# A table of routing entries laid out lane by lane in a decoder layer with a mixture of experts

## The chip, the cores and the metric

The kernel runs on one core of one Trainium2 chip. The metric is the device time of one execution in microseconds (us), median over runs.

## What is computed

One pre-norm decoder layer over x of 16 sequences x 256 tokens x 256 channels: single-head causal attention with ALiBi, cross-attention with 16 heads to a context of the same size, then a mixture of 8 experts of which each token takes 2. Cut to what matters here:

```
x = x + attn(layernorm(x))
x = x + cross_attn(layernorm(x), ctx)
h = layernorm(x)
p = softmax(h @ w_gate); top_v, top_i = top_k(p, 2); g = top_v / sum(top_v)
x = x + sum over the 2 chosen experts e of g[e] * (silu(h @ Wg[e]) * (h @ Wu[e])) @ w_down[e]
```

## The kernel before

The kernel is one program with an instruction stream for each engine, written out by hand: PE (TensorE), DVE (VectorE), ACT (ScalarE), POOL (GpSimd) and SP (SyncE, which only starts DMAs). Each stream is in order; semaphores tie them together.

**First stage, attention.** A pipelined loop of `iteration(b, ...)` works on four sequences at once: the front (norms, projections and causal attention, functions `f_...`) of sequence b+2, the maxima of the head scores (`h_max`) of b+1, the cross-attention of b, and the tail (output projection, third norm, gate, top-2, placing; functions `t_...`) of b-1. Tails run in iterations 1 to 14, so sequences 0 to 13 are placed there, and the last two are placed inside the expert stage. At the same time the expert weights are split into two halves of 16 bits and stored.

**Placing.** Each (token, choice) becomes an entry of 8 bytes, its row number and its gate. The entries lie in a table in HBM, `entries`, with a region of 4096 + 128 places for each of the 8 experts and 128 dummies, 33920 in all. `t_place` on DVE adds the rank of each token within its expert to the next free place of the region (`t_rank`, `t_pick`, `t_pos`) and casts the sum to an integer (`t_pos_i`, L1382). In the loop `t_next_row` and the last two `h_max` of the iteration come behind `t_pos_i` on DVE. POOL waits for `pos_sb` in `scatter` (L662 to L674) and starts four indirect DMAs (L672), each of which writes 128 entries to the places in one column of `pos_i`. They are the last work of POOL's iteration; the first of its next one is `xn_rest` (L679), which computes the low half `xn_h` of the next sequence's normalised input. PE waits for that half in `f_q1_rest` (L1780).

**Second stage, experts.** The table is read in slots of 128 entries of one expert. There are 71 slots in 4 streams. DVE works out a small table `slot_tab` (first entry, expert, whether the expert is new), for the first 16 slots after 13 sequences (`early_table`), for the rest after all 16 (`late_table`). SP reads the first entry of a slot from it and starts a DMA that brings the 128 entries to 128 partitions (`entries_at`, L534). DVE casts the row numbers (L1662), POOL gathers the rows with an indirect DMA (L756), PE transposes them, multiplies them with the gate, up and down weights of the expert, and POOL adds the results to the output with another indirect DMA (L766). In the steady part `entries_at` of a slot is started some 4 slots before `slot_rows` uses what it brings.

At the start `fill` (L1523 to L1526 on DVE, L726 on POOL) writes dummy row numbers, 4096 to 4223, over the whole table.

Of the kernel before, what the change touches and what calls it, by code (L numbers as in the profile page):

```python
# [28 lines left out]
I32 = mybir.dt.int32  # L29
U8 = mybir.dt.uint8  # L30
ALU = mybir.AluOpType
# [4 lines left out]
P = 128  # L36
NT = S // P
# [3 lines left out]
E, F, TOPK = 8, 1024, 2  # L41
# [8 lines left out]
SLOT = 128  # L50
STREAMS = 4
EARLY = 16
# [4 lines left out]
TABLE = GROUPS * STREAMS  # L57
# [3 lines left out]
REGION = B * S + SLOT  # L61
DUMMY = E * REGION
ENTRIES = DUMMY + SLOT
FP = 4
ROW, GATE = range(2)
FC = F // P
# [10 lines left out]
def decoder_layer(nc, x, ctx, mask, w_qk, w_v, slope, wq, wk, wv, wfc, w_gate, w_gu, w_down, out):  # L77
    with ExitStack() as stack:
        def sb(name, shape, dt=F32):
            return stack.enter_context(nc.sbuf_tensor(name, shape, dt))  # L80
# [3 lines left out]
        def ab(name, shape, dt=F32):  # L84
            return attention.enter_context(nc.sbuf_tensor(name, shape, dt))
# [11 lines left out]

        entries = nc.dram_tensor("entries", [ENTRIES, 2], F32, kind="Internal").ap()
        normed = nc.dram_tensor("normed", [B * S + SLOT, D], F32, kind="Internal").ap()
# [56 lines left out]
        rank = sb("rank", [P, NT, E])  # L156
        onehot_pos = sb("onehot_pos", [P, NT, TOPK, E])
        pos_f = sb("pos_f", [P, NT * TOPK])
        pos_i = sb("pos_i", [P, 2, NT * TOPK], U32)
        entry = sb("entry", [P, 2, NT * TOPK, 2])  # L160
        next_row = sb("next_row", [P, E])
# [21 lines left out]
        slot_r1 = sb("slot_r1", [1, TABLE])  # L183
        slot_r2 = sb("slot_r2", [1, TABLE])
        slot_tab = sb("slot_tab", [1, 3, TABLE], I32)

        slot_entry = sb("slot_entry", [P, TABLE, 2])
# [12 lines left out]

        fill_i = ab("fill_i", [P, ENTRIES // P], I32)
        fill = ab("fill", [P, ENTRIES // P, 2])
        alibi = ab("alibi", [P, P + S])
# [51 lines left out]
        act_t = sb("act_t", [P, 2, 2 * SLOT])  # L255
        act_hi = sb("act_hi", [P, FP, 2 * SLOT], F16)
        act_lo = sb("act_lo", [P, FP, 2 * SLOT], F16)
        y_sb = sb("y_sb", [P, STREAMS, D])
# [14 lines left out]
        def bank_v(n):  # L273
# [39 lines left out]
        chosen_sb, rank_ps, place_step, rank_sb, entry_sb, pos_sb = map(  # L313
            sem, "chosen_sb rank_ps place_step rank_sb entry_sb pos_sb".split())
# [4 lines left out]
        slot_step, table_sb, fill_step = map(sem, "slot_step table_sb fill_step".split())  # L319
        entry_in, row_sb, place_sb, y_out = sems("entry_in", STREAMS), sem("row_sb"), sem("place_sb"), sem("y_out")  # L320
# [14 lines left out]
        ROW_SETS = 2 * 3 + 1  # L335
        LN_STEPS = 2
        GATE_STEPS = 13
        PLACE_STEPS = 3

        def attention_loop(eng, first_fronts, iteration):  # L340

# [27 lines left out]
        def _(sp):  # L369
# [159 lines left out]
            attention_loop(sp, first_fronts, iteration)  # L529


            def entries_at(s, j):
                row = sp.value_load(slot_tab[0:1, 0, bass.ds(s, 1)], min_val=0, max_val=DUMMY)
                sp.dma_start(slot_entry[:, bass.ds(s, 1)], entries[bass.ds(row, SLOT)].rearrange("(t p) w -> p t w", p=P)  # L534
                             ).then_inc(entry_in[j], 16)

            def expert(s):
                return sp.value_load(slot_tab[0:1, 1, bass.ds(s, 1)], min_val=0, max_val=E - 1)
# [37 lines left out]
            def slot(s, j, weights, ahead):  # L576

                if weights:
                    e, new = expert(s + STREAMS), other(s + STREAMS)
                    sp.wait_ge(gu_ps, FP * s + FP)  # L580
                    load_gate_up(e, j, new)
# [20 lines left out]
        def _(pool):  # L602
# [15 lines left out]
            def rsqrt_norm2(n):  # L618
# [9 lines left out]
                           allow_small_or_imprecise_dtypes=True).then_inc(pool_const, 1)  # L628
            nc.gpsimd.iota(ids[:], pattern=[[S, B], [P, NT], [0, TOPK]], base=0, channel_multiplier=1,
                           allow_small_or_imprecise_dtypes=True).then_inc(pool_const, 1)  # L630
            nc.gpsimd.iota(fill_i[:], pattern=[[1, ENTRIES // P]], base=0, channel_multiplier=ENTRIES // P
                           ).then_inc(pool_const, 1)
            early, late = EARLY // STREAMS, LATE // STREAMS
            for to, stride in ((slot_id, EARLY_STRIDE), (slot_order, early)):
                nc.gpsimd.iota(to[:, 0:EARLY].rearrange("a (i j) -> a i j", j=STREAMS),
                               pattern=[[1, early], [stride, STREAMS]], base=0, channel_multiplier=0,
                               allow_small_or_imprecise_dtypes=True).then_inc(pool_const, 1)
                nc.gpsimd.iota(to[:, EARLY:TABLE].rearrange("a (i j) -> a i j", j=STREAMS),
                               pattern=[[1, late], [late, STREAMS]], base=0, channel_multiplier=0,
# [8 lines left out]
                                    pattern=[[-1, P]], channel_multiplier=1).then_inc(pool_const, 1)  # L648
            nc.gpsimd.affine_select(out=tri[:], in_=tri[:], compare_op=ALU.is_gt, fill=0.0, base=0,
                                    pattern=[[1, P]], channel_multiplier=-1).then_inc(pool_const, 1)  # L650
# [4 lines left out]
                                    pattern=[[-1, P]], channel_multiplier=1).then_inc(pool_const, 1)  # L655
            nc.gpsimd.affine_select(out=alibi[:, P:P + S], in_=alibi[:, P:P + S], compare_op=ALU.is_ge, fill=NEG,
                                    base=P, pattern=[[-1, S]], channel_multiplier=1).then_inc(pool_const, 1)
# [64 lines left out]
                    scatter(b - 1, 1 - p, h)  # L722

            FILL = 16
            pool.wait_ge(fill_step, 3)
            nc.gpsimd.dma_start(entries.rearrange("(p j) w -> p j w", p=P), fill[:]).then_inc(scattered[1], FILL)  # L726
            def first_fronts():
                xn_rest(0)
# [89 lines left out]
        def _(act):  # L818
# [219 lines left out]
            def act_round(s, f):  # L1038
                act.wait_ge(act_sb, FP * s + f + 1)
                if not isinstance(s, int) or s > 0:  # L1040
                    if f < FP - 1:
                        act.wait_ge(act_used, (FP - 1) * (s - 1) + f + 1)
                    else:
# [69 lines left out]
        def _(vec):  # L1113
# [249 lines left out]
            def t_next_row(c):  # L1363
                vec.wait_ge(place_step, PLACE_STEPS * c + 1)
                nc.vector.tensor_tensor(next_row[:], next_row[:], tail[:, NT * E:(NT + 1) * E], ALU.add
                                        ).then_inc(rank_sb, 1)

            def t_pick(c):
                vec.wait_ge(place_step, PLACE_STEPS * c + 1)
                for t in range(NT):  # L1370
# [8 lines left out]

            def t_pos_i(c, p):  # L1380
                vec.wait_ge(place_step, PLACE_STEPS * c + 3)
                nc.vector.tensor_copy(pos_i[:, p], pos_f[:]).then_inc(pos_sb, 1)  # L1382

            def t_place(c, p):
                t_rank(c)
# [135 lines left out]
            nc.vector.tensor_copy(next_row[:], region0[:])  # L1521

            nc.vector.memset(fill[:], 0.0).then_inc(fill_step, 1)  # L1523
            nc.vector.tensor_scalar(fill_i[:], fill_i[:], SLOT - 1, None, ALU.bitwise_and).then_inc(fill_step, 1)
            vec.wait_ge(fill_step, 2)
            nc.vector.tensor_scalar(fill[:, :, ROW], fill_i[:], float(B * S), None, ALU.add  # L1526
                                    ).then_inc(fill_step, 1)
            vec.wait_ge(pool_const, 17)
# [37 lines left out]
            def then(ins):  # L1566
                step[0] += 1
                ins.then_inc(slot_step, 1)
                vec.wait_ge(slot_step, step[0])
# [36 lines left out]
            def early_table(part):  # L1606
                if part == 0:
                    count_rows(EARLY_TOKENS)
                    slots_of(0)
                    ends_of(slots_f, 0, EARLY)  # L1610
                if part == 1:

                    then(nc.vector.tensor_reduce(early_past[:, 1:E + 1], past[:, 0:EARLY].rearrange("a k e -> a e k"),
                                                 AX.X, ALU.add))
                    then(nc.vector.tensor_tensor(early_used[:, 0:E], early_past[:, 0:E], early_past[:, 1:E + 1],
                                                 ALU.subtract))
                    then(nc.vector.tensor_scalar(jump_use[:], early_used[:, 0:E], -1.0, None, ALU.mult))
                    jumps(EARLY)
                if part == 2:
                    experts(0, EARLY)  # L1620
                    slot_firsts(0, EARLY)
                    then(nc.vector.tensor_copy(slot_tab[:, 0, 0:EARLY], slot_r1[:, 0:EARLY]))
                    nc.vector.memset(slot_tab[:, 2, 0:STREAMS], 1)
                    nc.vector.tensor_tensor(slot_tab[:, 2, STREAMS:EARLY], slot_ec[:, STREAMS:EARLY],
                                            slot_ec[:, 0:EARLY - STREAMS], ALU.not_equal).then_inc(table_sb, 1)

            def late_table(part):
                if part == 0:
                    count_rows(B)
                    slots_of(SLOT - 1)  # L1630
                if part == 1:
                    then(nc.vector.tensor_tensor(slots_left[:], slots_f[:], early_used[:, 0:E], ALU.subtract))
                    ends_of(slots_left, EARLY, LATE)
                    then(nc.vector.tensor_tensor(jump_use[:], early_used[:, 1:E + 1], slots_f[:], ALU.subtract))
                if part == 2:
                    jumps(LATE)
                    experts(EARLY, LATE)
                if part == 3:
                    slot_firsts(EARLY, LATE)
                    then(nc.vector.scalar_tensor_tensor(  # L1640
                        slot_r2[:, EARLY:TABLE], early_used[:, 0:1].to_broadcast([1, LATE]), float(SLOT),
                        slot_r1[:, EARLY:TABLE], ALU.mult, ALU.add))
                    then(nc.vector.tensor_scalar(slot_tab[:, 0, EARLY:TABLE], slot_r2[:, EARLY:TABLE], float(DUMMY), None,
                                                 ALU.min))
                    nc.vector.tensor_tensor(slot_tab[:, 2, EARLY:TABLE], slot_ec[:, EARLY:TABLE],
                                            slot_ec[:, EARLY - STREAMS:TABLE - STREAMS], ALU.not_equal
                                            ).then_inc(table_sb, 1)
# [639 lines left out]
```

## Time and profile before

| | |
|---|---|
| median of 3 runs | 1111.97 us (1109.94 to 1113.19) |
| profiled execution, its own time | 1111.15 us |
| span of the profile | 1109.4 us |
| around the span | 1.75 us |
| PE busy | 1054.3 us, 95% of the span |
| DVE, ACT, POOL busy | 654.0, 656.1, 525.1 us |
| DMA | 142.76 MB, mean 129 GB/s |

The span runs from the first to the last instruction. The first stage ends at about 500 us, the rest is the expert stage. Engines overlap, so an engine's busy share tells little by itself: what counts at any moment is which wait ended last. Times in the rows below are counted from the start of the span.

### The profile page before, as it was taken

How to read it: one execution, taken by the hardware profiler on the slowest of the kernel's cores; microseconds unless marked ns; L12 is line 12 of the kernel's file. 1: busy time of each engine (PE TensorE's matmuls, PEld its weight loads, DVE VectorE, ACT ScalarE, POOL GpSimd, SP SyncE). 2: the span in 40 equal slices, each digit the busy share in tenths (PEclk: the TensorE clock that was granted, in tenths of full speed). 3: DMA queues.
4: the chain of work that ended last, by engine and by line, in shares of the span. 5: the costliest groups of instructions: out<-in, count | busy, mean ns of one | idle time of the engine just before them, and what ended most of it. 6: DMA issues, size and time to landing. Idle time of an engine off the chain costs nothing.

```text
span 1109.4 us, 37008 instructions
## 1 busy us (share of the span) xinstructions
PE 1054.3 (95%) x12828; PEld 896.1 (81%) x12828; DVE 654.0 (59%) x2156; ACT 656.1 (59%) x1446; POOL 525.1 (47%) x565
## 2 busy tenths in 40 slices
PE   5789999999999999889999999999999999999996
PEld 4556777777777767547989999999999999999995
DVE  6667777777777777754464444444444444444442
ACT  7589988888888888555433443444444344434342
POOL 7566777777777776332253232323333333323332
PEclk9899999999999999889999999999999999999998
DMA  7755555555555553268222451294121211238211
GB/s 237 220 179 176 175 165 171 168 171 178 172 173 179 182 170 116 90 209 311 44 36 41 142 147 33 33 379 136 29 38 29 33 33 29 38 104 293 38 29 20
DMA packets 91672, 142.76 MB, mean 129 GB/s; under 512 B 20961, under 2 KB 69537, under 8 KB 88289
## 3 DMA queue, kind: packets, MB, share of 16 engines
q1 hardware_dynamic: 75790, 122.95, 33.3%
q0 software_dynamic: 15808, 19.09, 10.2%
q8 instruction: 31, 0.51, 0.2%
q14 instruction: 25, 0.20, 0.1%
q10 hardware_dynamic: 18, 0.01, 0.0%
HBM read 268.13 MB, written 43.47 MB: 281 GB/s over the span
## 4 chain that ended last, share of the span: by engine, by line
PE 74%; DVE 8%; issue 6%; POOL 5%; ACT 3%; DMA 2%; SPq 2%; DVEq 0%; POOLq 0%; ACTq 0%
PE front L2174 17%; PE t_ring L2174 16%; PE s_ring L2192 8%; PE pv L2192 8%; PE pv L1948 4%; PE t_ring L1933 3%; PE s_ring L1915 3%; POOL entries L672 3%; PE front L1780 3%; DVE nmax L1207 2%; PE tail L1789 2%; PE front L1789 2%; PE s_ring L1767 2%; PE front L1853 2%; POOL xn_h L679 1%
## 5 line engine op out<-in xcount | busy, mean ns | idle before, releaser
L766 POOL DMA_INDIRECT out<-y_sb,place_i x71 | 111.9, 1576 | 320.4 <-DVE y_sb L1676 126.3
L2174 PE MATMUL front<-rows_hi,wgu_sb 128*128 128x128 f16 x2272 | 213.5, 219 | 0.0
L2174 PE MATMUL t_ring<-rows_hi,wgu_sb 128*128 128x128 f16 x2272 | 213.4, 219 | 0.0
L1207 DVE TENSOR_REDUCE nmax<-s_ring 128x2 f32<-128x512 f32 x256 | 170.1, 684 | 71.5 <-PE s_ring L1915 70.1
L2174 PE MATMUL front<-rows_lo,wgu_sb 128*128 128x128 f16 x1136 | 197.6, 219 | 0.0
L2174 PE MATMUL t_ring<-rows_lo,wgu_sb 128*128 128x128 f16 x1136 | 197.6, 219 | 0.0
L908 ACT ACTIVATE probs_t<-t_ring,mask_bias 128x512 f32<-128x512 f32 x256 | 170.8, 700 | 21.5 <-PE t_ring L1933 13.0
L2174 PEld LDWEIGHTS front<-rows_hi,wgu_sb 128*128 128x128 f16 x2272 | 180.5, 98 | 2.4 <-issue 0.8
L2174 PEld LDWEIGHTS t_ring<-rows_hi,wgu_sb 128*128 128x128 f16 x2272 | 180.5, 98 | 1.6
L1070 ACT ACTIVATE silu_g<-t_ring 128x256 f32<-128x256 f32 x142 | 54.6, 385 | 166.1 <-PE t_ring L2174 166.1
L1070 ACT ACTIVATE silu_g<-front 128x256 f32<-128x256 f32 x142 | 54.4, 384 | 163.1 <-PE front L2174 163.1
L1707 DVE SCALAR_TENSOR_TENSOR act_t<-t_ring,silu_g 128x256 f32<-128x256 f32 x142 | 60.2, 424 | 150.6 <-ACT silu_g L1070 150.6
L1707 DVE SCALAR_TENSOR_TENSOR act_t<-front,silu_g 128x256 f32<-128x256 f32 x142 | 60.2, 425 | 142.5 <-ACT silu_g L1070 142.4
L697 POOL TENSOR_TENSOR w_halves<-w_scaled,w_halves 128x256 f16<-128x256 f32 x192 | 124.3, 679 | 20.1 <-ACT w_scaled L937 20.0
L820 ACT ACTIVATE act_hi<-act_t 128x256 f16<-128x256 f32 x284 | 116.4, 410 | 17.8 <-DVE act_t L1707 17.8
L2192 PE MATMUL s_ring<-wd_sb,act_hi 128*128 128x256 f16 x576 | 117.8, 273 | 3.7 <-DVE act_lo L1656 3.7
L756 POOL DMA_INDIRECT rows<-normed,row_i x72 | 73.5, 1020 | 99.9 <-DVE row_i L1662 78.4
L1656 DVE TENSOR_TENSOR act_lo<-act_t,act_hi 128x256 f16<-128x256 f32 x284 | 118.3, 416 | 0.2 <-ACT act_hi L820 0.2
L2192 PE MATMUL pv<-wd_sb,act_hi 128*128 128x256 f16 x560 | 114.6, 273 | 0.0
L2174 PEld LDWEIGHTS t_ring<-rows_lo,wgu_sb 128*128 128x128 f16 x1136 | 111.1, 98 | 1.6
L2174 PEld LDWEIGHTS front<-rows_lo,wgu_sb 128*128 128x128 f16 x1136 | 111.2, 98 | 1.6
L1933 PE MATMUL t_ring<-q_stack,k_stack 128*128 128x256 f16 x512 | 99.5, 279 | 4.2 <-DMA q_stack<-nmax_t 2.0
(263 smaller groups left out, 2123.6 us busy)
## 6 DMA issues: line engine op xcount, KB each, us to landing
wgu_sb<-gu_split SPq DMA_DIRECT2D x71, 2048.0 KB
wd_sb<-down_split SPq DMA_DIRECT2D x71, 1024.0 KB
w_piece<-in_w_gu SPq DMA_DIRECT2D x32, 512.0 KB, 5.5
gu_split<-w_halves SPq DMA_DIRECT2D x32, 512.0 KB, 3.8
w_piece<-in_w_down SPq DMA_DIRECT2D x16, 512.0 KB, 6.5
down_split<-w_halves SPq DMA_DIRECT2D x16, 512.0 KB, 4.3
x_in<-in_x SPq DMA_DIRECT2D x16, 256.0 KB, 2.8
ctx_in<-in_ctx SPq DMA_DIRECT2D x16, 256.0 KB, 3.1
```

Of the source, the lines that this page charges most:

```text
L697: o = nc.gpsimd.tensor_tensor(w_halves[:, i, 1, c:c + LOCKED], w_scaled[:, i, c:c + LOCKED], w_halves[:, i, 0, c:c + LOCKED], ALU.subtract)
L756: nc.gpsimd.indirect_dma_start(out=rows[:, j], out_offset=None, in_=normed[0:known], in_offset=bass.IndirectOffsetOnAxis(ap=row_i[:, j:j + ...
L766: nc.gpsimd.indirect_dma_start(out=out, out_offset=bass.IndirectOffsetOnAxis(ap=place_i[:, j:j + 1], axis=0), in_=y_sb[:, j], in_offset=No ...
L820: return nc.scalar.activation(to, frm, ACT.Copy)
L908: nc.scalar.activation(probs_t[:, g % 2, r], t_ring[r][:].rearrange("p (j q) -> p j q", j=2), ACT.Exp, bias=mask_bias[:, g % 2, bass.ds(b, ...
L1070: nc.scalar.activation(silu_g[:, f % 2], gu_ring[f][:, 0:2 * SLOT], ACT.Silu, scale=1 / (WSCALE * RSCALE)).then_inc(silu_sb, 1)
L1207: nc.vector.tensor_reduce(nmax[:, n // HJ, :, n % HJ], s_ring[n % 2][:].rearrange("p (r k) -> p r k", r=2), AX.X, ALU.max, negate=True).th ...
L1656: nc.vector.tensor_tensor(act_lo[:, f], act_t[:, f % 2], act_hi[:, f], ALU.subtract).then_inc(alo_sb, 1)
L1707: nc.vector.scalar_tensor_tensor(act_t[:, f % 2], gu_ring[f][:, 2 * SLOT:4 * SLOT], ASCALE / (WSCALE * RSCALE), silu_g[:, f % 2], ALU.mult ...
L1933: o = nc.tensor.matmul(t_ring[r][:, jj * S:(jj + 1) * S], k_stack[:, p, r, 2 * jp + jj, kt * P:(kt + 1) * P], q_stack[:, p, 2 * jp + jj], ...
L2174: o = nc.tensor.matmul(gu_ring[f][:, part * SLOT:(part + 1) * SLOT], wgu_sb[j][:, w, at:at + P], r[:, j % 2, c], start=(i == 0), stop=(i = ...
L2192: o = nc.tensor.matmul(down_banks[j % 2][:, 0:D], a[:, f, k * SLOT:(k + 1) * SLOT], wd_sb[j][:, w, tile_ * D:(tile_ + 1) * D], start=(tile ...
```

## The change

The place of an entry in the table is changed. Where entry n stood at position n, it now stands at position (n mod 128) x 265 + n / 128 (whole part): lane n mod 128 holds 265 entries, one of each block of 128. By the numbers in the code, entries that follow each other then lie 265 x 8 = 2120 bytes apart. Three instructions are added to `t_pos_i`, which work that position out: the cast to an integer, the lane by a bitwise and, n + lane x (128 x 265 - 1), and the division by 128 together with the cast to the index. All four wait for the one before. `slot_tab` holds block numbers in place of entry numbers, with the division put into instructions that were there. The read of a slot takes one entry of each lane. The fill needs one instruction less, because all entries of a lane take the same dummy.

```diff
+BLOCKS = ENTRIES // SLOT
...
+        lane_i = sb("lane_i", [P, 2, NT * TOPK], I32)
+        at_f = sb("at_f", [P, NT * TOPK])
...
-        PLACE_STEPS = 3
+        PLACE_STEPS = 6
...
+            lanes = entries.rearrange("(p t) w -> p t w", p=P)
+
             def entries_at(s, j):
-                row = sp.value_load(slot_tab[0:1, 0, bass.ds(s, 1)], min_val=0, max_val=DUMMY)
-                sp.dma_start(slot_entry[:, bass.ds(s, 1)], entries[bass.ds(row, SLOT)].rearrange("(t p) w -> p t w", p=P)
-                             ).then_inc(entry_in[j], 16)
+                block_ = sp.value_load(slot_tab[0:1, 0, bass.ds(s, 1)], min_val=0, max_val=BLOCKS - 1)
+                sp.dma_start(slot_entry[:, bass.ds(s, 1)], lanes[:, bass.ds(block_, 1)]).then_inc(entry_in[j], 16)
...
-            nc.gpsimd.iota(fill_i[:], pattern=[[1, ENTRIES // P]], base=0, channel_multiplier=ENTRIES // P
+            nc.gpsimd.iota(fill_i[:], pattern=[[0, BLOCKS]], base=0, channel_multiplier=1
...
-            pool.wait_ge(fill_step, 3)
+            pool.wait_ge(fill_step, 2)
...
             def t_pos_i(c, p):
                 vec.wait_ge(place_step, PLACE_STEPS * c + 3)
-                nc.vector.tensor_copy(pos_i[:, p], pos_f[:]).then_inc(pos_sb, 1)
+                nc.vector.tensor_copy(lane_i[:, 0], pos_f[:]).then_inc(place_step, 1)
+                vec.wait_ge(place_step, PLACE_STEPS * c + 4)
+                nc.vector.tensor_scalar(lane_i[:, 1], lane_i[:, 0], SLOT - 1, None, ALU.bitwise_and).then_inc(place_step, 1)
+                vec.wait_ge(place_step, PLACE_STEPS * c + 5)
+                nc.vector.scalar_tensor_tensor(at_f[:], lane_i[:, 1], float(SLOT * BLOCKS - 1), pos_f[:], ALU.mult, ALU.add
+                                               ).then_inc(place_step, 1)
+                vec.wait_ge(place_step, PLACE_STEPS * c + 6)
+                nc.vector.tensor_scalar(pos_i[:, p], at_f[:], 1 / SLOT, None, ALU.mult).then_inc(pos_sb, 1)
...
-            nc.vector.tensor_scalar(fill_i[:], fill_i[:], SLOT - 1, None, ALU.bitwise_and).then_inc(fill_step, 1)
-            vec.wait_ge(fill_step, 2)
+            vec.wait_ge(fill_step, 1)
...
-                    then(nc.vector.tensor_copy(slot_tab[:, 0, 0:EARLY], slot_r1[:, 0:EARLY]))
+                    then(nc.vector.tensor_scalar(slot_tab[:, 0, 0:EARLY], slot_r1[:, 0:EARLY], 1 / SLOT, None, ALU.mult))
...
-                    then(nc.vector.tensor_scalar(slot_tab[:, 0, EARLY:TABLE], slot_r2[:, EARLY:TABLE], float(DUMMY), None,
-                                                 ALU.min))
+                    then(nc.vector.tensor_scalar(slot_tab[:, 0, EARLY:TABLE], slot_r2[:, EARLY:TABLE], float(DUMMY),
+                                                 1 / SLOT, ALU.min, ALU.mult))
```

## Rows read from the trace of the kernel before

**Rows 1.** The page, part 1: busy time, share and instructions of each engine.

```profile
PE 1054.3 (95%) x12828; PEld 896.1 (81%) x12828; DVE 654.0 (59%) x2156; ACT 656.1 (59%) x1446; POOL 525.1 (47%) x565
```

**Rows 2.** Windows, one iteration of the loop: length, busy time per engine, clock, DMA.

```profile
268.06:296.68 28.62, 27.98 (x260) 20.37 (x261) 22.01 (x76) 25.28 (x48) 20.84 (x25) 1.00 0.54 175
```

**Rows 3.** Chain that ended last, the same iteration: start, length, engine and line.

```profile
283.35 0.18 DVE pos_i L1382
...
283.56 0.77 issue
...
289.25 1.17 POOL xn_h L679
...
290.47 1.05 PE front L1780 x8
```

**Rows 4.** Timeline of PE, same iteration: start, length, operation [idle before, releaser].

```profile
285.47 0.38 PE L1767 MATMUL s_ring<-ident,nmax 128*16 128x128 f32 x2
...
290.47 1.05 PE L1780 MATMUL front<-xn_h,w_split 128*128 128x256 f16 x8 [0.33 <-POOL xn_h L679]
```

**Rows 5.** Waits of PE's weight loads, 86 to 460 us: total, times, longest.

```profile
PEld front L1780 <- POOL xn_h L679: 7.2, 13, 0.7
```

**Rows 6.** Timeline of DVE around the cast, same iteration.

```profile
283.13 0.19 DVE L1377 TENSOR_REDUCE pos_f<-onehot_pos 128x4 f32<-128x32 f32 x1
283.35 0.17 DVE L1382 CAST pos_i<-pos_f 128x4 uint32<-128x4 f32 x1
283.43 0.16 DVE L1365 TENSOR_TENSOR next_row<-next_row,tail 128x8 f32<-128x8 f32 x1
283.50 1.28 DVE L1207 TENSOR_REDUCE nmax<-s_ring 128x2 f32<-128x512 f32 x2
```

**Rows 7.** Timeline of DVE, expert stage: slots 0 and 5, with the late table.

```profile
514.81 0.42 DVE L1707 SCALAR_TENSOR_TENSOR act_t<-t_ring,silu_g 128x256 f32<-128x256 f32 x1 [0.88 <-ACT silu_g L1070]
...
561.17 0.42 DVE L1707 SCALAR_TENSOR_TENSOR act_t<-t_ring,silu_g 128x256 f32<-128x256 f32 x1 [0.33 <-ACT silu_g L1070]
...
562.41 0.16 DVE L1580 TENSOR_SCALAR slots_i<-count_i 1x8 int32<-1x8 int32 x1
562.60 0.16 DVE L1582 CAST slots_f<-slots_i 1x8 f32<-1x8 int32 x1
563.22 0.42 DVE L1707 SCALAR_TENSOR_TENSOR act_t<-t_ring,silu_g 128x256 f32<-128x256 f32 x1 [0.46 <-ACT silu_g L1070]
```

**Rows 8.** Timeline of POOL: a scatter in the loop, the first gathers after it.

```profile
285.71 0.97 POOL L672 DMA_INDIRECT entries<-entry,pos_i  x1 [0.31 <-issue]
...
487.21 1.04 POOL L756 DMA_INDIRECT rows<-normed,row_i  x1 [18.29 <-DVE row_i L1662]
488.55 0.98 POOL L756 DMA_INDIRECT rows<-normed,row_i  x1 [0.31 <-issue]
```

**Rows 9.** Timeline of DVE, last maxima between the stages.

```profile
484.29 1.88 DVE L1207 TENSOR_REDUCE nmax<-s_ring 128x2 f32<-128x512 f32 x3
486.09 0.32 DVE L1662 CAST row_i<-slot_entry 128x1 uint32<-128x1 f32 x4
```

**Rows 10.** Timeline of PE at the same place.

```profile
486.23 0.60 PE L1767 MATMUL s_ring<-ident,nmax 128*16 128x128 f32 x2 [0.80 <-DVE nmax L1207]
```

**Rows 11.** Chain that ended last, the first 60 us.

```profile
14.59 0.16 DVE fill_i L1524
```

**Rows 12.** Timeline of SP's queue in the loop iteration.

```profile
288.29 0.60 SPq L453 DMA_DIRECT2D q_stack<-q_lo  x1
```

**Rows 13.** DMA from 284 to 290 us: queue, packets, MB, share of 16 engines.

```profile
q0 software_dynamic: 96, 0.00, 1.3%
```

**Rows 14.** DMA issues of the whole span: issues, KB each, median us to landing.

```profile
slot_entry<-entries SPq DMA_DIRECT2D x72, 1.0 KB, 1.7
```

**Rows 15.** Windows, columns as in rows 2: expert stage, and between the stages.

```profile
550.00:553.00 3.00, 2.14 (x32) 1.91 (x31) 1.00 (x3) 2.83 (x7) 0.00 (x0) 1.00 0.02 0
...
488.00:494.00 6.00, 4.59 (x23) 2.60 (x25) 0.99 (x5) 2.73 (x5) 4.89 (x6) 0.50 0.67 187
```

## Prediction

> **What bounds the kernel now.** I read the page first: PE is busy 95% of the span [rows 1], so whatever makes PE stand still is paid in full, and little else is. Then the windows, one iteration of the attention loop at a time: an iteration takes 28.6 us, PE is busy for 27.98 of them at full clock, and every other engine has room [rows 2]. The 0.64 us in which PE stands are therefore the only place where the loop is bound by something else. The chain of waits says by what [rows 3]. It runs from the cast of the positions on DVE, `pos_i`, through a fixed 0.77 us ahead of POOL's first scatter, through four scatters, through `xn_h`, the first work of POOL's next iteration, into PE's `f_q1_rest`. PE's timeline shows the same from the other side: idle for 0.33 us at 290.47, released by `xn_h` [rows 4]. This is no accident of one iteration: PE's weight loads wait 13 times for `xn_h` between 86 and 460 us, 7.2 us in all [rows 5]. (13, because the first `xn_h` of the stretch has no scatter ahead of it.) So the chain is a loop that closes on itself once in an iteration: PE hands its scores to DVE, DVE places the tokens, POOL scatters, POOL makes `xn_h`, PE goes on. Its length is the period of the loop. The change puts three instructions into it.
>
> **What one added instruction costs.** On DVE `pos_i` starts 0.22 us after `pos_f`, on which it depends, and lasts 0.17 [rows 6]. A chain of tiny dependent operations on one partition, which holds a cast and an integer operation, runs at 0.19 from start to start [rows 7]. The three new ones are of the same kind (4 elements in each of 128 partitions, each waiting for the one before), so I take 0.20 each, 0.60 in all; the ends are 3 x 0.19 = 0.57 and 3 x 0.22 = 0.66. The old cast becomes the first of the four and costs what it did.
>
> A rule of the Trainium skill speaks for less. "VectorE: DVE Perf Modes", section "The DRAIN you can't avoid", says that a semaphore after each of a row of copies costs nothing over one after the last. By that rule the three would cost what operations without a wait cost; the trace disagrees for operations this short.
>
> In the rows, `next_row`, which waits for nothing new, starts 0.08 after `pos_i`, against the 0.22 of the dependent step [rows 6]. What the smaller figure would make of the time is the first rival.
>
> **In the loop.** Places are worked out in iterations 1 to 13. Scatters of iterations 1 to 12 are followed by an `xn_h` in the next iteration; that is 12 times. PE stands there already, so nothing covers the delay: 12 x 0.60 = 7.2 us (6.8 to 7.9). In the thirteenth no `xn_h` follows; I cost it at nothing, covered by POOL's wait for the output projection's input.
>
> What stands behind the three on DVE is late by 0.6 too: `next_row`, the last two maxima and `q_lo`. The maxima end at 283.50 + 1.28 = 284.78 [rows 6], and PE transposes them at 285.47 [rows 4]: 0.69 of cover for 0.60. If the cover were gone, PE would come later to a place where it waits for `xn_h` anyway (0.33 now, 0.33 + 0.60 then), so it would still cost nothing. `q_lo` is shipped by SP at 288.29, as the last of a row of DMAs [rows 12], over 2 us after it would be ready. On POOL nothing behind `xn_h` can set a new bound, since all that waits for it on PE lies behind the same wait.
>
> **Between the stages and after.** The fourteenth placing lies ahead of the last three maxima on DVE [rows 9], and PE waits 0.80 for these [rows 10]: no cover, +0.6. The first gather hangs on `row_i` right behind them and moves along. In the expert stage there are two more placings. In slot 0 DVE idles 0.88 behind the placing: covered. In slot 5 it idles 0.33 at the next product and 0.46 two products later [rows 7]: the product is 0.27 late, the next gap takes that up, PE works from four banks in turn and does not wait there: nothing, at most 0.3. Range for the whole part: 0.5 to 1.3.
>
> **At the start.** One bitwise and over 265 elements goes. It stands in the chain ahead of the fill, POOL and `xn_h` with 0.16 us [rows 11]; with its hand-over -0.2.
>
> **Scatters and reads.** What the new layout does to the DMAs themselves is worth nothing here. The scatter's packets take 1.3% of 16 engines in 6 us, 1.25 us over 96 packets or 13 ns each [rows 13]. Who waits for a scatter to land? POOL, one iteration later; SP, before the first reads, when the slot table on DVE comes later; and again at slot 8. None of them appears as a wait. The read of a slot lands in 1.7 us [rows 14], some four slots before it is used. It moves 8 bytes to each of 128 partitions before and after. The trace shows no strided read, so its bounds are a gain of all of the 1.7 us and a loss of as much again; both ends are covered by the four slots in the steady part. For the first four slots DVE reads what came only behind its maxima [rows 9], so a read that lands earlier gains nothing. Division of the block numbers rides on instructions that were there: nothing. I take zero for the whole item.
>
> **Sum.** 7.2 + 0.6 - 0.2 = +7.6 us. Against the profiled execution's own time, 1111.15 (span 1109.4 and 1.75 around it), that is 1118.8. The median of the runs lies 0.8 above that execution, so the predicted time is 1111.97 + 7.6 = 1119.6 us, 0.7% slower.
>
> **Rivals.**
> (a) The three cost only what operations without a wait cost, 0.08 each [rows 6]: 12 x 0.24 + 0.24 - 0.2 = +2.9, 1114.9 us, within 0.3%. Against it: every dependent pair in [rows 6, 7] stands 0.19 or more apart. 6%. (The rule of the Trainium skill above would end here.)
> (b) Not slower: POOL's 0.77 us ahead of the first scatter [rows 3] is preparation that needs no positions, and it overlaps with the later arrival of `pos_i`. It decides once POOL may start it 0.6 earlier than the release. Then the loop costs nothing, and +0.6 - 0.2 gives 1112.4. For it: POOL is idle then. Against: ahead of the first gather POOL had been idle for 18.29 us, with ample time to prepare, and it started at 487.21, still 0.80 after the casts of `row_i` ended at 486.09 + 0.32 [rows 8, 9]. So it comes after the release. 6%.
> (c) Faster, the layout doing what a layout can do: the 0.31 between two scatters is POOL held up by entries written close to each other, and it goes when they lie 2120 bytes apart. Three such gaps in 12 iterations: -11.2, so 1108.4 us. Against: the gap ahead of a gather of rows of 1 KB is the same 0.31, and the instructions take 0.97 and 0.98 [rows 8]. 3%.
> "DMA: Bandwidth & Descriptors" of the Trainium skill, section "Specifications", says that transfers under 512 bytes become read-modify-writes, and entries side by side would share such a piece of memory; the 13 ns a packet show no queue building up from that.
> (d) Much slower: with 0.93 us of waiting at one place PE's granted clock falls to its lower level, as between the stages, where it is 0.50, 1.2 of 2.4 GHz, for 6 us with 4.59 busy [rows 15]. Half of that work is lost time, 2.3 us in 12 iterations, +27.5: 1147 us. Against: in the expert stage PE is busy for 2.14 of 3 us, 0.86 idle, and the clock stays at 1.00 [rows 15]. 4%.
>
> **How the numbers follow.** A measurement of this kernel can tell about 0.3%, 3.3 us, from no change. The forecast (slower) has 79%, (a) 6%, (b) 6%, (c) 3%, (d) 4%, and 2% I leave for a loop that is slower through something else. Slower by over 0.3%: 0.79 + 0.04 + 0.02 = 0.85; within: 0.12; faster: 0.03. The forecast's own ends: 6.8 + 0.5 - 0.2 = 7.1 and 7.9 + 1.3 - 0.2 = 9.0 over the median, 1119.1 to 1121.0, widened by the scatter of the runs shown (2.0 below the median, 1.2 above): 1117.1 to 1122.2. Taking in (a) at the lower end leaves out (b), (c), (d), some 13%, and a small part of the forecast's tails: 1114.5 to 1123.0.
>
> **What would show it.** The windows of the loop should read 29.2 us for an iteration in place of 28.6, with PE's busy time unchanged and the clock at 1.00. PE's wait for `xn_h` should be 0.93 where it is 0.33, and PE's weight loads should wait some 14 us for it in all. DVE should show four operations of line `t_pos_i` at 0.2 from start to start, POOL its 0.80 behind the last of them as before, and scatters of 0.97 at the same distance. The read of a slot may land earlier or later than 1.7 us without a wait for it. The prediction is wrong if the period grows by less than 0.5 although DVE shows the 0.6, since then the chain was not closed; or if the added operations stand 0.08 apart; or if scatters, or waits for their landing, changed.

## The result and the profile after

The changed kernel takes 1119.07 us, median of 10 runs (1117.41 to 1122.10). The kernel before, run alternately with it, takes 1113.04 us, median of 10 (1109.94 to 1116.02). The ratio is 1.0055, 95% interval 1.0039 to 1.0070, so the change costs 6.1 us (4.3 to 7.8), where +7.6 was forecast. The predicted time, 1119.6, is closer than the predicted difference, because the kernel before was 1.07 us slower in these runs than in the three it started from.

The page of the changed kernel, its span and its part 1:

```profile
span 1117.6 us, 37085 instructions
...
PE 1055.2 (94%) x12828; PEld 894.8 (80%) x12828; DVE 661.7 (59%) x2203; ACT 657.3 (59%) x1446; POOL 523.5 (47%) x565
```

Against [rows 1] PE is busy 0.9 us longer, in a span that is 8.2 us longer: PE waits more, and DVE has 47 instructions more. The windows say where. Columns as in [rows 2]: two iterations that follow each other, then twelve in one, all cut where PE starts the product of v and the probabilities.

```profile
276.34:305.56 29.22, 28.03 (x262) 20.26 (x260) 22.58 (x79) 25.45 (x48) 20.78 (x26) 1.00 0.53 165
305.56:334.78 29.22, 28.18 (x262) 20.31 (x261) 22.46 (x79) 25.37 (x48) 20.82 (x26) 1.00 0.56 178
100.84:451.90 351.06, 337.36 (x3111) 243.49 (x3109) 269.83 (x932) 305.03 (x565) 248.80 (x299) 1.00 0.52 168
```

The same twelve iterations of the kernel before, cut at the same product:

```profile
99.86:443.84 343.98, 336.25 (x3111) 244.41 (x3109) 263.62 (x896) 303.28 (x565) 248.84 (x299) 1.00 0.54 171
```

One iteration takes 29.22 us in place of 28.62 [rows 2], twelve take 351.06 - 343.98 = 7.08 us more, the clock is 1.00 in all of them, and DVE has 36 instructions more: three in each iteration. The chain that ended last in the changed kernel, in one iteration (start, length, engine and line), answers to [rows 3]:

```profile
287.59 0.20 DVE pos_f L1381
...
287.81 0.18 DVE lane_i L1386
...
288.02 0.18 DVE lane_i L1388
...
288.22 0.17 DVE at_f L1390
...
288.42 0.18 DVE pos_i L1393
...
288.63 0.77 issue
289.40 1.07 POOL entries L676
...
294.30 1.18 POOL xn_h L683
...
295.53 1.05 PE front L1790 x8
```

The cast that closed the chain at 0.22 behind `pos_f` still starts 0.22 behind it, under the name `lane_i`. The three new operations then follow at 0.21, 0.20 and 0.20 us, 0.61 in all. The 0.77 ahead of the scatter is what it was. The waits, from 100.84 to 451.90 us (engine, line, what is waited for: total, times, longest), first PE's, then POOL's:

```profile
PE front L1790 <- POOL xn_h L683: 8.6, 12, 1.0
...
POOL entries L676 <- DVE pos_i L1393: 24.4, 12, 2.2
```

and in the same stretch of the kernel before:

```profile
PE front L1780 <- POOL xn_h L679: 3.6, 10, 0.5
...
POOL entries L672 <- DVE pos_i L1382: 17.2, 12, 1.5
```

POOL's wait for the positions has grown by 7.2 us, 0.60 in each of twelve iterations. PE's wait for `xn_h` has grown by 5.0 only. PE's timeline of the changed kernel (start, length, operation, idle before and its releaser) shows why; its first two lines are the iteration above, the last three the next one:

```profile
289.93 0.38 PE L1777 MATMUL s_ring<-ident,nmax 128*16 128x128 f32 x2
...
295.53 1.05 PE L1790 MATMUL front<-xn_h,w_split 128*128 128x256 f16 x8 [0.89 <-POOL xn_h L683]
...
319.14 0.38 PE L1777 MATMUL s_ring<-ident,nmax 128*16 128x128 f32 x2
319.70 0.63 PE L1777 MATMUL tail<-ident,o_t 128*128 128x128 f32 x4 [0.19 <-issue]
...
324.74 1.05 PE L1790 MATMUL front<-xn_h,w_split 128*128 128x256 f16 x8 [0.55 <-POOL xn_h L683]
```

and DVE's timeline of the same two places:

```profile
288.57 1.28 DVE L1211 TENSOR_REDUCE nmax<-s_ring 128x2 f32<-128x512 f32 x2
...
317.78 1.28 DVE L1211 TENSOR_REDUCE nmax<-s_ring 128x2 f32<-128x512 f32 x2
```

The maxima end at 289.85 and 319.06, and PE transposes them 0.08 later both times; before, 0.69 lay between [rows 4, 6]. The transposes themselves are not late: they start 1.31 behind the product ahead of them, in both kernels. But in the second place PE's next operation starts 0.56 behind them, where it is 0.21 in the first and 0.21 or 0.22 in all iterations before. PE's loop holds two iterations, and these transposes are its last work before it turns back: the gap stands at each of the four turns, put down to "issue", and behind the transposes of no other iteration. So PE is later on its way to `xn_h` in every second iteration, and waits 0.89 or 0.55 there by turns.

What the new layout could have done to the DMAs shows in POOL's timeline of the changed kernel

```profile
289.40 1.07 POOL L676 DMA_INDIRECT entries<-entry,pos_i  x1 [2.03 <-DVE pos_i L1393]
290.77 0.97 POOL L676 DMA_INDIRECT entries<-entry,pos_i  x1 [0.31 <-issue]
```

and in its DMA queues (packets, MB, share of 16 engines) and issues (count, KB each, median us to landing):

```profile
q0 software_dynamic: 15808, 19.09, 10.2%
...
slot_entry<-entries SPq DMA_DIRECT2D x72, 1.0 KB, 1.7
```

Scatters of 0.97 us at a distance of 0.31 and reads that land in 1.7 us stand in [rows 8, 14] with the same numbers.

### The profile page after: what moved, and what is told of

It is laid out like the page before. It is cut to its first block, busy times and chain, and to the rows that moved or that the text cites. A ratio compares the mean times of both kernels' runs of the same rounds, so it can differ in the third digit from the quotient of the medians.

```text
span 1117.6 us, 37085 instructions
## 1 busy us (share of the span) xinstructions
PE 1055.2 (94%) x12828; PEld 894.8 (80%) x12828; DVE 661.7 (59%) x2203; ACT 657.3 (59%) x1446; POOL 523.5 (47%) x565
## 3 DMA queue, kind: packets, MB, share of 16 engines
q0 software_dynamic: 15808, 19.09, 10.2%
## 4 chain that ended last, share of the span: by engine, by line
PE 73%; DVE 9%; issue 6%; POOL 6%; ACT 2%; DMA 2%; SPq 1%; DVEq 0%; POOLq 0%; ACTq 0%
PE front L2184 16%; PE t_ring L2184 16%; PE s_ring L2202 8%; PE pv L2202 8%; PE pv L1958 4%; POOL entries L676 3%; PE s_ring L1925 3%; PE t_ring L1943 3%; DVE nmax L1211 3%; PE front L1790 3%; PE tail L1799 2%; PE front L1863 2%; PE front L1799 2%; PE s_ring L1777 2%; POOL xn_h L683 1%
```

## Experiments

The theory: the time lies in the length of the chain from the positions through the scatter into `xn_h`, and the layout costs or gives nothing. The rivals: the layout itself has a price that happens to be near it; DVE's extra work costs the time wherever it stands; the difference came with the execution.

**The old layout with three operations ahead of the cast, and the changed kernel once more.** The first leaves every place in the table as it was: the bitwise and is made, and multiplied by zero.

```diff
-nc.vector.tensor_copy(pos_i[:, p], pos_f[:]).then_inc(pos_sb, 1)
+nc.vector.tensor_copy(lane_i[:, 0], pos_f[:]).then_inc(place_step, 1)
+vec.wait_ge(place_step, PLACE_STEPS * c + 4)
+nc.vector.tensor_scalar(lane_i[:, 1], lane_i[:, 0], SLOT - 1, None, ALU.bitwise_and).then_inc(place_step, 1)
+vec.wait_ge(place_step, PLACE_STEPS * c + 5)
+nc.vector.scalar_tensor_tensor(at_f[:], lane_i[:, 1], 0.0, pos_f[:], ALU.mult, ALU.add).then_inc(place_step, 1)
+vec.wait_ge(place_step, PLACE_STEPS * c + 6)
+nc.vector.tensor_scalar(pos_i[:, p], at_f[:], 1.0, None, ALU.mult).then_inc(pos_sb, 1)
```

> The old layout, with three operations of the same kinds and sizes put ahead of the cast in the placing (their result is the position itself, so the table is as before). Theory of the chain: the cost of the change is the 0.6 us that three dependent DVE operations put on the closed chain of the loop, and the layout costs nothing: period of an iteration 29.2 us (28.6 before), PE waits 0.9 at xn_h, time +6 to +8 us, ratio 1.005 to 1.007. Rival of the layout: the cost comes from strided reads and writes of the table: ratio within 0.998 to 1.002, period 28.6. Rival of the room on DVE: 0.6 us more work on DVE in each iteration, wherever it stands: same as the chain, 1.005 to 1.007.

> The changed kernel once more, on the chip and in the rounds of its neighbours. Chain: the same time as old_three_ahead within 2 us (the bitwise and less at the start is worth 0.2). Layout: slower than old_three_ahead by 4 us or more. Its second profile also shows whether the clock dip of PE at 53 to 57 us, which put 1.2 us on the start of the first profile, comes again: by the chain it belongs to the execution and not to the change.

Old layout, three ahead: 1118.23 us, ratio 1.0060 (1.0042 to 1.0079). The changed kernel again: 1117.12 us, ratio 1.0052 (1.0035 to 1.0070). Twelve iterations of each in the windows, first the old layout with three ahead:

```profile
99.75:450.62 350.87, 337.21 (x3111) 243.49 (x3109) 269.39 (x932) 304.65 (x565) 248.51 (x299) 1.00 0.53 168
```

then the changed kernel again:

```profile
98.22:449.20 350.98, 337.41 (x3111) 243.47 (x3109) 269.97 (x932) 304.74 (x565) 248.43 (x299) 1.00 0.53 168
```

350.87 and 350.98 beside 351.06: the operations alone, without the layout, cost what the change costs. The layout is worth nothing that can be measured.

**Four operations behind the cast, and six ahead of it.** The first puts the three and a last copy behind `pos_i`, on DVE and in the way of the maxima, but not in the way of the scatter; the second runs the three twice.

```diff
 nc.vector.tensor_copy(pos_i[:, p], pos_f[:]).then_inc(pos_sb, 1)
+nc.vector.tensor_copy(lane_i[:, 0], pos_f[:]).then_inc(place_step, 1)
...
+nc.vector.tensor_scalar(lane_i[:, 0], at_f[:], 1.0, None, ALU.mult).then_inc(place_step, 1)
```

```diff
+nc.vector.tensor_copy(lane_i[:, 0], pos_f[:]).then_inc(place_step, 1)
...
+nc.vector.tensor_copy(lane_i[:, 0], at_f[:]).then_inc(place_step, 1)
...
+nc.vector.tensor_scalar(pos_i[:, p], at_f[:], 1.0, None, ALU.mult).then_inc(pos_sb, 1)
```

> The old layout, with four such operations in a row behind the cast, so that the scatter is released as early as before, and the free places, the last two maxima and q_lo come some 0.6 to 0.7 us later on DVE. Chain: period of an iteration stays 28.6, +0.7 between the stages, ratio 1.000 to 1.002. Room on DVE: period 29.2 or more, ratio 1.005 to 1.007. Layout: 1.000.

> The old layout, with six operations ahead of the cast in place of three. Chain: 0.2 us for each added operation, period 29.8, +14.4 in the loop and +1.2 between the stages, ratio 1.012 to 1.014. If a part of the cost of three was something else than their length on the chain (a single event, the clock, the start), the second three cost clearly less or more than the first.

Behind the cast: 1113.32 us, ratio 1.0011 (0.9998 to 1.0023), with 0.67 us more ahead of the maxima. Its steady iterations take about 28.72 us, 0.1 more than before, and its profile has a first one of 29.96, so that the twelve sum to 346.26. PE's timeline shows where the 0.1 lies:

```profile
318.45 0.39 PE L1777 MATMUL s_ring<-ident,nmax 128*16 128x128 f32 x2
319.03 0.63 PE L1777 MATMUL tail<-ident,o_t 128*128 128x128 f32 x4 [0.20 <-issue]
```

It is the gap at the turn of PE's loop again, 0.58 to 0.64 from start to start at the four turns and 0.22 to 0.24 in the iterations between; here little of the wait for `xn_h` is left to cover it. In the first iteration PE waits 0.96 us for the DMA of `q_lo`, behind two DMA issues on SP that took 2.99 us where they take 1.24 in the kernel before. So DVE's extra work beside the chain costs a little, and not the 7 us that it costs on the chain. Six ahead: 1126.92 us, ratio 1.0135 (1.0116 to 1.0154), 29.82 us for an iteration. The windows of six ahead, twelve iterations:

```profile
101.12:459.04 357.92, 338.75 (x3110) 243.45 (x3109) 275.14 (x968) 304.85 (x565) 248.41 (x299) 1.00 0.52 165
```

343.98, 351.06, 357.92: three operations cost 7.1 us, three more 6.9. PE's timeline of six ahead, one iteration:

```profile
294.40 0.39 PE L1783 MATMUL s_ring<-ident,nmax 128*16 128x128 f32 x2 [0.44 <-DVE nmax L1209]
...
300.02 1.05 PE L1796 MATMUL front<-xn_h,w_split 128*128 128x256 f16 x8 [0.89 <-POOL xn_h L681]
```

Here the cover of the maxima is gone and PE waits 0.44 for them, which end 0.06 ahead of the transposes, and yet the period grows by the same 0.60 as with the first three: a wait on the way to a place where PE waits anyway costs nothing.

**The new layout with one step less in the chain.** The division by 128 starts beside the bitwise and; the last operation casts to the index.

```diff
 nc.vector.tensor_copy(lane_i[:, 0], pos_f[:]).then_inc(place_step, 1)
+nc.vector.tensor_scalar(at_f[:], pos_f[:], 1 / SLOT, None, ALU.mult).then_inc(place_step, 1)
 vec.wait_ge(place_step, PLACE_STEPS * c + 5)
 nc.vector.tensor_scalar(lane_i[:, 1], lane_i[:, 0], SLOT - 1, None, ALU.bitwise_and).then_inc(place_step, 1)
...
+nc.vector.scalar_tensor_tensor(pos_i[:, p], lane_i[:, 1], (SLOT * BLOCKS - 1) / SLOT, at_f[:], ALU.mult, ALU.add).then_inc(pos_sb, 1)
```

> The new layout, worked out with two dependent operations more than before in place of three (the division of the position by 128 is done beside the cast, and the last step adds). Chain: 0.2 an operation and 0.07 for the one that stands beside the cast, period 29.0 to 29.1, +5 to +6 us against +7.6, ratio 1.004 to 1.0055. Layout: the same as the changed kernel, 1.0055 or more.

1115.57 us, ratio 1.0034 (1.0023 to 1.0045), a little under what was expected; an iteration takes 29.08. DVE's timeline:

```profile
287.11 0.17 DVE L1386 CAST lane_i<-pos_f 128x4 int32<-128x4 f32 x1
287.19 0.16 DVE L1387 TENSOR_SCALAR at_f<-pos_f 128x4 f32<-128x4 f32 x1
287.38 0.17 DVE L1389 TENSOR_SCALAR lane_i<-lane_i 128x4 int32<-128x4 int32 x1
287.59 0.16 DVE L1391 SCALAR_TENSOR_TENSOR pos_i<-lane_i,at_f 128x4 uint32<-128x4 int32 x1
```

The operation that waits for nothing starts 0.08 behind the one before, the two that wait 0.19 and 0.21. `pos_i` comes 0.48 behind the first cast in place of 0.61, and the period is 0.46 over the one before in place of 0.60.

**The scatter one iteration later.** If the chain through the scatter is the cost, opening it must take the cost away. The scatter of a sequence moves to the next iteration, three columns ahead of the second `xn_h` of POOL's iteration and one behind it; POOL's first iterations are written out.

```diff
+                if late:
+                    scatter(b - 2, p, h - 1 + p, 0, 3)
                 if f:
                     xn2_rest(b + 2)
-                if c:
-                    scatter(b - 1, 1 - p, h)
+                if late:
+                    scatter(b - 2, p, h - 1 + p, 3, 4)
...
+            iteration(13, 1, 6, True, True, True, True, False)
+            scatter(12, 0, 6)
```

> The old layout, and in the loop POOL scatters the entries of a sequence one iteration later, where it idles (three columns ahead of the low half of the second norm's input, one behind it), so that no scatter stands ahead of xn_h any more. Chain: the chain through the scatter is open; PE no longer waits for xn_h, the period falls from 28.6 to about 28.3 (busy 28.0 and 0.3 for ctx_h), some -4 us, ratio 0.995 to 0.998. If POOL was not on the chain: 28.6, ratio 1.000.

> The new layout with the scatter moved in the same way. Chain: the three operations lose their place on the chain, period about 28.3 as with the old layout, and only the 0.6 to 0.8 between the stages is left: ratio to the kernel before 0.996 to 0.999, within 2 us of old_scatter_later. Layout: 4 us or more above old_scatter_later. Room on DVE: period 28.9 or more.

Both miss. The old layout gives 1118.75 us, ratio 1.0060 (1.0042 to 1.0078), the new one 1113.16, ratio 1.0012 (1.0003 to 1.0021). For the new layout that is already most of the 6 us back, though its steady iterations take 28.66 and 28.75 by turns, not the 28.3 that was expected. In the old one the steady period did fall, to some 28.4 us, but the second of the twelve took 32.02 and the tenth 30.34. Behind the loop both lost time too; POOL's timeline of the new layout there:

```profile
453.88 0.98 POOL L676 DMA_INDIRECT entries<-entry,pos_i  x1 [0.17 <-issue]
458.21 0.96 POOL L676 DMA_INDIRECT entries<-entry,pos_i  x1 [3.35 <-DMA entries<-entry,pos_i]
...
462.99 1.16 POOL L683 TENSOR_TENSOR o_nh<-o_nt,o_nh 128x512 f16<-128x512 f32 x1
```

The thirteenth scatter follows the twelfth at once and waits 3.35 us for it to land, and `o_nh` stands behind it.

**The written-out program alone, and the late scatter in its old place.** The first control only writes POOL's iterations 1 and 2 out. The other two keep the scatter behind `xn2_rest`, but take the entries of the sequence before.

```diff
-                if c:
-                    scatter(b - 1, 1 - p, h)
+                if late:
+                    scatter(b - 2, p, h - 1 + p)
```

> The kernel before, old layout, every operation in its old place and order; only POOL's program is written out for iterations 0, 1 and 2 and loops over 3 to 10, as in the two kernels with the later scatter, where the kernel before loops over 1 to 10. If the two long iterations of the old layout with the later scatter come from the written-out program, they show here too: about 3 us more in one iteration near the loop's start, ratio 1.003 to 1.006. If they come from the moved scatter, this is the kernel before: ratio 0.9985 to 1.0015, period 28.6 us in every iteration.

> Old layout, each sequence's four scatters one iteration later and at the old place in POOL's order, behind xn2's low half. In the kernel before the first scatter waited 1.43 us of POOL's time for the positions (idle ahead of it at 284.33); now the positions are an iteration old, and POOL needs only the 0.44 us that the earlier placing showed ahead of a scatter without a wait. So xn_h is made some 1.0 us earlier and PE's 0.33 us wait for it goes: period about 28.3 us, twelve iterations 4 us less, ratio 0.995 to 0.998. If the later scatter's two long iterations come back whatever its place, 1.002 to 1.006 and two intervals over 30 us.

> The changed kernel with its four scatters one iteration later at the old place in POOL's order. The three added operations are then ahead of nothing that waits: if the chain through the scatter is the whole cost of the change, the period falls from 29.2 to 28.3 to 28.7 us, and the ratio is that of the old layout with the same move, within 0.001: 0.996 to 0.999 if neither shows long iterations. If something else of the new layout costs time, the ratio stays at 1.004 or above.

The written-out program is free: 1111.77 us, ratio 1.0008 (0.9998 to 1.0018). The late scatter in the old place is slow again: 1120.11 us, ratio 1.0078 (1.0063 to 1.0092) in the old layout, more than either case expected, with a steady period of 28.3 to 28.5 and longer iterations of 30.30, 29.53 and 29.88; 1116.57 us, ratio 1.0048 (1.0032 to 1.0063), in the new. By its ratio alone the last would have spoken for a price of the new layout. Its profile doesn't: twelve iterations

```profile
100.06:444.10 344.04, 338.43 (x3110) 242.76 (x3109) 272.13 (x932) 301.90 (x565) 244.72 (x295) 1.00 0.54 171
```

take what they take in the kernel before (343.98), with the three operations on DVE. The rest is PE's wait behind the loop, new layout

```profile
PE tail L1809 <- POOL o_nh L683: 3.2, 1, 3.2
```

and old layout

```profile
PE tail L1799 <- POOL o_nh L679: 5.3, 1, 5.3
```

It is the thirteenth scatter, ahead of `o_nh` on POOL.

**The end mended.** `o_nh` first, then three columns, the reciprocal root, and the last column.

```diff
-            scatter(12, 0, 6)
...
             out_rest(B - 3)
+            scatter(12, 0, 6, 0, 3)
             rsqrt_tail(B - 3)
+            scatter(12, 0, 6, 3, 4)
```

> The changed kernel with the later scatter and one thing more: behind the loop, the thirteenth scatter no longer stands ahead of the output projection's low half o_nh on POOL. With the later scatter POOL waited 3.35 us there for the scatter before to land, then started four, and o_nh came at 462.99, 0.55 us later than in the kernel before although the loop had ended 0.9 us earlier. Now o_nh comes first, then three of the four, the reciprocal root, and the last. If that place is what the later scatter gave away, the 2.1 us that were lost between the loop's end and the end of the span come back in good part: 0.5 to 2 us less than the later scatter alone, ratio 0.9985 to 1.0005. If the loss lies elsewhere, the ratio stays at 1.001 to 1.002.

> The same for the old layout, where the later scatter alone gave 1.006 and where PE waited 1.6 us for o_nh behind the loop: 1.8 to 2.5 us less, ratio 1.0035 to 1.0045, if the two long iterations come back; near 0.998 to 1.0 if they were that one profile's. Unchanged at 1.005 to 1.007 if o_nh is not what gives the time away.

The new layout: 1112.17 us beside 1112.28, ratio 1.0000 (0.9991 to 1.0009). The time is that of the kernel before, with all three operations still there. Windows and POOL's timeline behind the loop:

```profile
100.18:445.31 345.13, 339.05 (x3110) 242.29 (x3109) 273.28 (x932) 301.68 (x565) 245.25 (x295) 1.00 0.54 171
```

```profile
464.38 1.15 POOL L683 TENSOR_TENSOR o_nh<-o_nt,o_nh 128x512 f16<-128x512 f32 x1 [6.81 <-ACT o_nh L936]
465.69 0.99 POOL L676 DMA_INDIRECT entries<-entry,pos_i  x1 [0.16 <-issue]
```

POOL now waits for ACT's `o_nh`, and the scatter for nothing. The old layout: 1115.13 us, ratio 1.0023 (1.0009 to 1.0037), better by more than was expected of the mended end, but its two long iterations are back (32.53 and 29.73). The first of them in the chain of waits:

```profile
140.10 2.04 SPq L449
...
142.81 2.22 SPq L449
...
146.35 1.96 DMA q_stack<-nmax_t
```

and in PE's waits from 115 to 160 us:

```profile
PE t_ring L1947 <- DMA q_stack<-nmax_t: 2.8, 1, 2.8
```

Two of the six DMA issues of `k_stack` on SP take 2.04 and 2.22 us where the other four take 0.59 to 0.63; `q_stack<-nmax_t`, behind them on SP, starts late and PE waits 2.8 us for it. In the kernel before, the four issues of `k_hi` took 3.03 in all at this place, here 5.61, and with the mended end in the new layout 2.85. What holds SP's issues, and why in the old layout, stays open. By the medians no version beats the kernel before; one of the nine runs of this one took 1110.67.

The open chain does not make the three operations free. Steady iterations with the mended end take 28.34 and 28.43 us by turns in the old layout, 28.67 and 28.74 in the new, some 0.3 more; the old layout's long iterations hide this in the times. In the old layout the maxima end 0.47 us or more ahead of PE's transposes and there is no gap at the loop's turn. In the new one they end 0.05 to 0.06 ahead, as close as in six ahead, where PE waits for them, and 0.59 lies behind the transposes at three of the four turns, 0.73 at the first. So there the operations seem to stand in the way of the maxima; no kernel without the long iterations was run to show it.

## Why the prediction was right, and where it missed

**The bound and the price of an operation: right.** PE's stall for `xn_h` closed the loop, and each added operation cost 0.20 us from start to start (0.21, 0.20, 0.20, against 0.19 to 0.22 taken from rows). The rival of 0.08 falls with that, by the spacing and by the period. "VectorE: DVE Perf Modes" of the Trainium skill, section "The DRAIN you can't avoid", tells of copies that took the same time with a semaphore after each as with one after the last. For four elements in a partition the trace disagrees: 0.08 from start to start without a wait, 0.19 to 0.21 with one.

**Twelve times in the loop: right.** 12 x 0.60 = 7.2 was the term; the twelve iterations measured 7.08 more, 6.89 in the old layout with three ahead and 7.00 in the repeat.

**The shape of the wait: partly wrong.** PE's wait for `xn_h` was to be 0.93 with busy time unchanged, and the weight loads were to wait some 14 us for it. It is 0.89 and 0.55 by turns, the weight loads wait 12.2 us (86 to 468 us), PE is busy 28.03 and 28.18 us where it was 27.98, and POOL, not PE, shows the full 0.60. The cover of 0.69 for the maxima did hold: 0.69 - 0.60 leaves 0.09, and 0.08 is what was left. The step that failed is that nothing else hung on this cover. It had also hidden what PE does where its loop turns: with 0.69 of cover the next operation starts 0.21 to 0.22 behind the transposes at the turns, with 0.20 (one step less in the chain) 0.44 to 0.48, with 0.08 (the changed kernel) 0.56 to 0.60, with none (six ahead) 0.58 to 0.62. That it is the loop's branch is read from the program; the trace only says "issue". It costs nothing in the changed kernel, because PE comes late to a place where it waits anyway, which the prediction had said of a lost cover; the six operations ahead show the same at 0.44.

**Between the stages: mis-sized at the end.** +0.6 was put there. The stall is seen. DVE's last maxima, then PE behind them, in the changed kernel:

```profile
493.18 2.08 DVE L1211 TENSOR_REDUCE nmax<-s_ring 128x2 f32<-128x512 f32 x3
```

```profile
493.92 0.61 PE L1925 MATMUL s_ring<-k_stack,q_stack 128*128 128x256 f16 x2 [1.10 <-DVE nmax L1211]
495.31 0.59 PE L1777 MATMUL s_ring<-ident,nmax 128*16 128x128 f32 x2 [0.79 <-DVE nmax L1211]
```

The second of these stands at 495.31 in place of 486.23 [rows 10], 9.08 later, where the twelve iterations had ended 8.06 later: 1.0 is added. But from the end of the twelve iterations to the end of the span it is 1117.6 - 451.90 = 665.7 us, 665.2 in the repeat, 665.6 before and 664.8 with POOL written out, which is the same work there. With six ahead, where 1.2 was expected, it is 1125.8 - 459.04 = 666.8. The expert stage gives the 0.6 back, or hides it within the spread of these profiles; the runs don't tell which.

**The start: not to be seen in the time.** -0.2 was put there. Ahead of the fill the chain did get shorter: from DVE's start on `fill` to POOL's start on `entries` it is 14.09 to 15.40 before and 14.91 to 16.07 after, 1.31 and 1.16. But the twelve iterations begin at 100.84 in the changed kernel's profile, at 98.22 in the repeat, at 99.86 before. The windows from 50 to 58 us show what goes with this, before

```profile
50.00:58.00 8.00, 5.92 (x40) 3.65 (x38) 6.93 (x13) 2.02 (x4) 5.56 (x7) 0.87 0.85 279
```

and after

```profile
50.00:58.00 8.00, 6.90 (x33) 3.67 (x30) 5.96 (x11) 1.68 (x3) 5.05 (x7) 0.57 0.84 271
```

The granted clock is 0.87 and 0.57, means between its two levels of 1.2 and 2.4 GHz (0.50 and 1.00), and 0.99 in the repeat of the changed kernel. The changed kernel has it low once and high once, so it goes with the execution. The medians differ by 6.1 us (4.3 to 7.8): the loop's 7.1 lies inside, and so does the sum of 7.6, but the two small terms cannot be told from nothing. That the predicted time came out within 0.5 us is in part luck: the kernel before ran 1.07 us slower, and the sum was 1.5 too large.

**Scatters and reads at zero: right.** The old layout with three ahead measured it: 1.0060 and 1.0052 to 1.0055 with the new layout, intervals that overlap. Rival (c), 0.31 between scatters that goes, falls: it is 0.31 and 0.30 in both layouts. Rival (b), POOL preparing ahead of time, falls with the 0.77 that still follows the last of the four operations. Rival (d) falls with a granted clock of 1.00 over twelve iterations. One reading was wrong: the prediction says that no wait for a scatter to land shows. There is one, on SP ahead of the first reads, in the kernel before

```profile
SPq L546 <- DMA entries<-entry,pos_i: 2.9, 1, 2.9
```

and 3.0 us long in the changed one. Behind it SP waits 10.2 and 10.1 us for the slot table, so it costs nothing in either.

## What to carry to other kernels

Look for the chain that closes on itself once in an iteration; an operation put into it costs its start-to-start distance times the number of iterations, however idle its engine is, and four such operations beside it cost 0.1% with an interval that holds zero. Opening the chain (here, scattering a sequence one iteration later) can win such an operation's time back; then look at the end of the loop for what now stands behind the moved step in the queue, and for the next path on which the operation stands. When a cover shrinks, ask for everything that it hides, the turn of a loop included. A layout that changes only where small writes go is worth an experiment of its own without the address arithmetic, and the arithmetic one without the layout.

## What the runs showed of the hardware beyond that

Where PE's loop turns, PE stood for some 0.2 us with no releaser but "issue" when DVE's maxima, the last thing that the loop's body waits for, ended only 0.05 to 0.08 us ahead of their use; it did not when they ended 0.62 us or more ahead. DMA issues of one kind on SP (`k_stack`, 64 KB) took 0.59 to 0.63 us or 2.04 to 2.22 within one iteration, with nothing in the waits that names a cause. A scatter that followed another at once waited 3.35 us for it to land in the kernel shown above, and 4.42 in the old layout with the same order. PE's granted clock in the same 8 us of the start was 0.57 and 0.99 in two executions of the changed kernel.
